# A graph aggregation kernel: in turn 0, TensorE's fetch for turn 1 moved ahead of the first aggregation, and GpSimd's fetches tied to TensorE's progress there

### Which function is being tuned?

```python
def _L0_gnn_ref(feat, weight, src, dst, etypes):
    h = feat[src]
    def step(m, rw):
        r, w_r = rw
        mask = jnp.where(etypes == r, 1.0, 0.0).astype(h.dtype)
        m = m + mask[:, None] * (h @ w_r)
        return (m, None)
    m, _ = jax.lax.scan(step, m0, (jnp.arange(16), weight))
    return jax.ops.segment_sum(m, dst, num_segments=feat.shape[0])
x = _layernorm(x + _L0_gnn_ref(x, L0_gnn_weight, src, dst, edge_type_16), axis=-1)
```

### Which lines change?

In turn 0, `fetch_own(1, 0)` stands ahead of the wait for `par_in` and of `aggregate(0, 0)`; before it stood behind both. For group 1 of turn 0, GpSimd waits on the count of fetched tiles `own_done[0]` ahead of tile 2 (value 2) and ahead of tiles 5, 7, 9 and 11 (values 4 to 7); before it waited on none. What ScalarE and VectorE run, and their order, are as before.

```diff
             def keep_pace(i, u, k):
 
                 if is_first(i):
+                    if u == 1 and k in (1, 3, 5, 7):
+                        pool.wait_ge(own_done[0], (4, 5, 6, 7)[k // 2])
+                        pool.nop(nofuse=True)
                     return
...
                 if not has_own(i, u):
                     for j in range(OWN[u]):
+                        if j == 2:
+                            pool.wait_ge(own_done[0], 2)
+                            pool.nop(nofuse=True)
                         pool.indirect_dma_start(
...
                 if is_first(i):
+                    fetch_own(i + 1, 0, not odd)
                     pe.wait_ge(par_in, 16)
                     aggregate(i, 0, odd, window_starts(i, 0))
-                    fetch_own(i + 1, 0, not odd)
                     aggregate(i, 1, odd, window_starts(i, 1))
                     pe.wait_ge(w_centered, 2)
                     return
```

### What did one profiled run look like?

One profiled execution on the slowest core, in us unless ns is written; L12 is line 12 of the kernel. 1 busy time (PEld: TensorE's weight loads), 2 busy tenths in 40 slices (PEclk: granted clock), 3 DMA queues, 4 the chain that ended last, 5 costly groups with the idle time before them and its releaser, 6 DMA issues.

```text
span 748.2 us, 26040 instructions
## 1 busy us (share of the span) xinstructions
PE 707.1 (95%) x9121; PEld 697.2 (93%) x9122; DVE 605.1 (81%) x2018; ACT 574.3 (77%) x1095; POOL 539.4 (72%) x576
## 2 busy tenths in 40 slices
PE   2599999999999999999999999999999999999975
PEld 1589999999999999999999999999999999999975
DVE  5988789778889778789788888788798787898835
ACT  6667887877877878777878878878778878878723
POOL 3777777777777777777777777777777777777760
PEclk9979999999999999999999999999999999999985
DMA  8323323223222223322323223222222222222111
GB/s 221 87 71 81 83 69 82 79 67 80 81 67 81 81 67 81 77 67 81 81 67 81 80 67 81 81 67 81 75 71 81 75 73 80 73 74 67 53 47 44
DMA packets 29423, 57.96 MB, mean 77 GB/s; under 512 B 11417, under 2 KB 11667, under 8 KB 29403
## 3 DMA queue, kind: packets, MB, share of 16 engines
q0 software_dynamic: 17984, 36.87, 19.0%
q1 hardware_dynamic: 11264, 20.41, 10.1%
q10 hardware_dynamic: 154, 0.42, 0.2%
HBM read 55.25 MB, written 2.40 MB: 77 GB/s over the span
## 4 chain that ended last, share of the span: by engine, by line
PE 91%; DVE 5%; issue 1%; DMA 1%; ACT 1%; POOLq 0%; POOL 0%; DVEq 0%; ACTq 0%
PE own L780 67%; PE agg L815 16%; PE rel L828 7%; DVE pick L551 2%; DMA x_sb<-in_x 1%; PE own L925 1%; DVE outT L659 0%; PE rel L835 0%; DMA rows<-x_parts,gidx 0%; ACT code L437 0%; DVE onehot L617 0%; DVE x_sb L693 0%; POOL rows L368 0%; DVE src_f L605 0%; DVE xp L570 0%
## 5 line engine op out<-in xcount | busy, mean ns | idle before, releaser
L368 POOL DMA_INDIRECT rows<-x_parts,gidx x558 | 529.8, 949 | 183.7 <-issue 145.5
L551 DVE TENSOR_SCALAR pick<-src_h,node 125x516 bf16<-125x516 f16 x1037 | 408.9, 473 | 21.7 <-ACT src_h L411 21.7
L780 PE MATMUL own<-xp,pick 125*128 125x192 bf16 x4148 | 386.6, 247 | 6.4 <-ACT code L437 3.2
L780 PEld LDWEIGHTS own<-xp,pick 125*128 125x128 bf16 x4148 | 347.7, 98 | 12.5 <-issue 8.9
L437 ACT ACTIVATE code<-src_h,node_off 125x516 uint8<-125x516 f16 x488 | 323.1, 722 | 7.9 <-PE own L780 6.3
L780 PE MATMUL own<-xp,code 125*128 125x192 bf16 x1952 | 201.8, 247 | 0.4 <-ACT code L437 0.4
L780 PEld LDWEIGHTS own<-xp,code 125*128 125x128 fp8e4 x1952 | 165.4, 98 | 0.8 <-ACT code L437 0.7
L447 ACT ACTIVATE rows<-own 128x384 bf16<-128x384 f32 x122 | 59.8, 490 | 129.2 <-PE own L780 128.7
L617 DVE TENSOR_SCALAR onehot<-ramp,krel 128x112 bf16<-128x112 bf16 x806 | 148.8, 261 | 0.0
L815 PE MATMUL agg<-onehot,rows 128*128 128x112 bf16 x2418 | 132.5, 215 | 12.1 <-DVE onehot L617 8.1
L815 PEld LDWEIGHTS agg<-onehot,rows 128*128 128x128 bf16 x2418 | 125.7, 100 | 14.6 <-issue 12.6
(11 more groups left out here) (67 smaller groups left out, 91.6 us busy)
## 6 DMA issues: line engine op xcount, KB each, us to landing
src_b<-in_src SPq DMA_DIRECT2D x61, 258.0 KB
rows<-x_parts,gidx POOLq DMA_INDIRECT x562, 2.5
x_parts<-xp SPq DMA_DIRECT2D x1, 728.0 KB
x_parts<-xp SPq DMA_DIRECT2D x1, 672.0 KB
out<-x_sb SPq DMA_DIRECT2D x2, 224.0 KB
x_sb<-in_x ACTq DMA_DIRECT2D x1, 364.0 KB
x_sb<-in_x SPq DMA_DIRECT2D x1, 336.0 KB
src_i<-in_src SPq DMA_DIRECT2D x1, 312.0 KB
```

Of the source, the lines that this page charges most:

```text
L368: pool.indirect_dma_start(rows[:, u, j, :], None, x_parts, bass.IndirectOffsetOnAxis(ap=gidx[:, u, j:j + 1], axis=0)).then_inc(rows_in[u] ...
L551: v.tensor_scalar(pick[u][:, b, 0:CUT * cut_width(u, odd)], src_h[u][:, :, 0:cut_width(u, odd)], node[:, b:b + 1], PICK, ALU.is_equal, ALU ...
L780: return nc.tensor.matmul(own_slot(u, h), hot, xp[:, b, 0:SPLIT, :].rearrange("p s d -> p (s d)"), start=(b == 0), stop=(b == NB - 1))
```

### How fast was the old version?

| | before |
|---|---|
| time, median of three (lowest to highest) | 750.8 us (749.67 to 751.4) |
| profiled execution, its time | 750.39 us |
| its span | 748.2 us |
| TensorE matmul busy | 707.1 us, 95% |
| VectorE busy | 605.1 us, 81% |
| ScalarE busy | 574.3 us, 77% |
| GpSimd busy | 539.4 us, 72% |
| mean granted TensorE clock | 0.979 |
| chain that ended last | PE 91%, DVE 5% |

### What did the forecast say?

The prediction took TensorE (95% busy) as the bound. It added 5.1 us of later second fetch, with the 1.0 us win inside, and 2.4 us of clock to +7.5 us: 758.3, stated as 758.2 us, range 755.4 to 759.8.

### Did it help?

New time over old: 1.0077, so slower.

| | before | after |
|---|---|---|
| median of ten runs each | 750.14 us (748.8 to 751.4) | 755.86 us (754.55 to 757.23) |
| ratio, 95% interval | | 1.0077 (1.0064 to 1.0090) |
| profiled execution, its time and span | 750.39 us, 748.2 us | 756.53 us, 754.7 us |
| TensorE matmul busy | 707.1 us | 708.1 us |

A forecast was written before the change was run, and what follows sets the result against it.

The forecast's parts named there:

- the early fetch wins about 1 us of start: Turn 0, TensorE: the fetch waits only for ScalarE's code blocks ending at 37.96, not until 39.01; 1.0 us won.
- The sum up to TensorE's second fetch: Turn 0: first aggregation ends near 50.7, ScalarE then works 8.5 us, next fetch starts near 59.4 instead of 54.37: +5.1 us.
- the price of 0.65 us for one pair of copies: ScalarE behind the first aggregation: two pairs at about 0.65 us each, 1.3 of the 8.5 us.
- The clock: TensorE idle from about 52.7 to 59.4 lets the clock fall to 1.2 GHz, costing the next fetch another 2.4 us.
- later start: TensorE's second fetch in turn 0 starts near 59.4 instead of 54.37: +5.1 us, the 1.0 us win already inside.
- the case that the clock holds: TensorE's idle stretch before the second fetch does not lower the clock: 755.9 us in total.
- GpSimd's waits: The added waits delay GpSimd's tiles by about 1 us, behind which TensorE does not wait.
- The way to the other side: ScalarE's chain hides in its neighbours' slack and only the earlier start remains: 749.8 us; faster was given 3%.
- a shift of its start in turn 1 reaches the end almost whole: TensorE, 95% busy, bounds the kernel; later turns leave almost no idle time in which a shift could vanish.

### Why the prediction held, and where its sizes were off

**The direction and the mechanism.** The prediction said that the early fetch wins about 1 us of start, that the first aggregation ends 8 us later for it, and that ScalarE, which handles that aggregation before it makes the code blocks of TensorE's next fetch, then holds TensorE up. (A code block is one of the eight one-hot blocks that ScalarE builds for each fetch.) That is the main cause. In the changed kernel the first aggregation ends at 50.5 us of the span instead of 42.83, ScalarE idles 11.73 us in front of it, and TensorE then idles 5.83 us until the eighth code block is done. With ScalarE making the eight blocks before that wait, and all else of the change kept, the kernel took 750.17 us instead of 755.86, and the idle stretch was gone. The kernel before with the same order of ScalarE took 749.88 us against 750.07, so the blocks had been hidden there and the loss belongs to the new order of TensorE.

**ScalarE keeps its order.** Nothing kept the eight blocks from being made earlier: their source tile was ready at 38.82 us, and the kernel that made them first finished them by 44.3. They waited only because they stand behind `take_agg(0, 0)`, the copying and clearing of the first aggregation, in ScalarE's program. The Trainium skill, TensorE: Matmul & The Clock Gate, section "Architectural detail", says of the queues that ScalarE and VectorE work strictly first in, first out. This trace agrees: 11.73 us of idle with runnable work behind the waiting instruction.

**The sum up to TensorE's second fetch.** The prediction put the end of the first aggregation near 50.7 us, 8.5 us of ScalarE's work behind it, and the start of the second fetch near 59.4. Measured were 50.5, 8.5 (50.55 to 59.07) and 59.31. Part of that precision is luck: the first fetch started at 38.29 and not at 37.96, and it paid 1.9 us for its start at the lower clock and not 2.4, so that its end, expected near 48.7, came at 48.4. And the price of 0.65 us for one pair of copies stood in none of the lines it was taken from, which show 0.27 us of it; the two pairs held up the chain for 1.2 us.

**The clock.** The prediction expected TensorE to fall to 1.2 GHz in the new idle stretch and took 2.4 us for it. It does fall: the granted clock is 0.71 over 54 to 58 us and 0.50 over 58 to 60 us, behind work that ended at 53.5 and ahead of a fetch that started at 59.31. This is the term that was mis-sized. The fetch took 9.77 us where a fetch at full clock takes 8.25: 1.5 us. With the stretch filled by products of zeros the clock stayed at 1.00, and the fetch took 8.25 us from the same start. The time of that kernel was 755.02 us against 755.86, with intervals that overlap, so the size of the term rests on the traces.

**The total.** Predicted were +7.5 us on 750.8, from 5.1 of later start and 2.4 of clock; measured were +5.7 us on 750.14. The trace shows 4.94 + 1.53 = 6.47 us, and it stays to the end of the span (6.5). The 1.0 us between forecast and trace is the clock term (0.87) and the later start (0.16; the prediction's own positions, 59.4 and 54.37, give 5.0 and not 5.1, and its sum 758.3 and not the 758.2 of its last line). The other 0.8 lie between these two profiled executions, whose spans differ by 6.5 us, and the medians of ten runs that each spread over 2.6 to 2.7 us, which no single step can be blamed for. The prediction also named 755.9 us, for the case that the clock holds. That the median, 755.86, fell there is chance and no sign of that case: the clock did fall, and the lower base, the smaller clock term and the 0.8 us above add up to the distance from 758.2. The median also lies only 0.5 us above the lower end of the range, 755.4.

**GpSimd's waits.** The waits that the change gives GpSimd were said to delay its tiles by about 1 us, with TensorE not waiting for them. In the changed kernel the wait for the fifth fetched tile held GpSimd 2.34 us (0.30 is usual), twice what was said, and TensorE waited for rows 4.4 us in the whole execution, against 4.1 before. With GpSimd's waits taken out and TensorE's new order kept, the kernel took 756.9 us, no less than with them. So they did not cause the loss. But under TensorE's old order the same waits alone cost 4.0 us (753.61 against 749.57), because there they ask for a fetch that has not begun. Their price depends on the order that they are paired with.

**The way to the other side.** The prediction named 749.8 us for the case that ScalarE's chain hides and only the early start is left. When ScalarE's chain was hidden, by making the eight blocks first, the time was 750.17 us, the same as before. Two things used up the earlier start. With the two aggregations back to back TensorE stood idle for 0.91 us between them, which it did not in the kernel before, and it was only 0.4 us earlier in the last full turn. And its last turn waits for GpSimd's rows: GpSimd's last tile came 0.8 us later, since its first tile of turn 1 must wait for the end of the first aggregation. The waits that the change adds are not needed for that: in the kernel with TensorE's new order and without them, the tile waited 2.32 us for the aggregation. So "a shift of its start in turn 1 reaches the end almost whole" was too simple: a loss of TensorE passed to the end (6.45 us in the last full turn, 6.5 in the span), a gain of 0.4 us did not.

### What carries over to other kernels?

Before moving work on the bounding engine, list what waits for the work that is pushed back, and read what the waiting engine has to do behind that wait in its own program order; here 7.7 us of delay of the first aggregation (50.5 against 42.83) turned into 5.8 us of idle of TensorE ahead of its second fetch. If the order must change, move the waiting engine's independent work ahead of the wait as well. And look for the engine that runs level with the bounding one: here a gain on one of two balanced engines came out as a longer wait in the tail.

### What did the runs show of the hardware that was not expected?

**Two aggregations back to back are not seamless.** Between them stands a 0.82 to 0.91 us gap marked "issue" in every kernel with TensorE's new order. The instructions of TensorE's queue for the line that reads the group starts point to the reason; in the changed kernel (queue, operation, durations in ns, first and last start):

```profile
L800 PEldq TENSOR_LOAD <-par_row x2: 1115/1206/1298, 46.9 to 50.0; - x2
```

The load of register values takes 1.1 to 1.3 us. The first of the two, at 46.9, is hidden behind the fetch; the second, at 50.0, ends behind the first aggregation's last product. In the changed kernel the gap cost nothing, because TensorE's wait for ScalarE followed it; with ScalarE's blocks made first, no such wait followed, and its 0.91 us are about as long as the start that the new order wins. That no kernel here took the load away leaves this read from the trace, not tested.

**The price of a start at the lower clock varies from one execution to the next.** From the start of TensorE's fetch behind the long idle stretch of turn 0 to the start of the aggregation behind it, the profiled executions of the four kernels with TensorE's new order took 10.13, 9.93, 10.31 and 11.24 us, where 8.25 us is the fetch at full clock: 1.7 to 3.0 us for the same work. The fetch that started first (37.12) paid most, so that the aggregations started only 1.2 us apart, from 47.81 to 49.00. The end of the kernel has such a place too: the last `relate` took 1.90 to 2.07 us in five of the seven profiled executions, and 3.52 us in the other two, with the clock at 0.50 throughout. Each of the two places could make up about half of the runs' spread of 2.6 us; that is an estimate from these executions, and no run here ties them together.

**GpSimd runs level with TensorE.** It issues a tile of 128 gathered rows every 1.25 us (0.94 busy, 0.30 between), 18 a turn, so 22.46 us, and TensorE's turn is 22.47 us (693.88 to 716.35 in the kernel before). The busy share of 72% hides this, as the 0.30 us between two issues are not counted as busy. Nor does an issue's end tell when the rows are there: in the kernel before the last issue ended at 726.35 and TensorE went on at 728.09. The Trainium skill, Perfetto Trace Analysis, section "Per-instruction lifecycle", says that for a DMA described by GpSimd's cores the profile's end is the end of writing its descriptors, not of moving the data; the 1.7 us here agree.
